# Two expert mixtures in blocks of two 64-row lanes, with the first layer norm moved to the front

### Which function is being tuned?

```python
x = x + tanh(g_xattn[0]) * L0_xattn(ctx, layernorm(x), ...)      # 64 recurrent steps
x = x + tanh(g_ffn[0])   * L0_ffn(layernorm(x), ...)
x = x + tanh(g_xattn[1]) * L1_xattn(layernorm(x), ctx, ctx, 0, mask)
x = x + tanh(g_ffn[1])   * L1_ffn(layernorm(x), ...)

# a mixture (L0: sigmoid scores, L1: softmax scores)
w, idx = top_k(scores, K); w = w / sum(w)
g, u = x @ Wg[e].T, x @ Wu[e].T                # for every expert e
out = sum over the chosen e of w * ((silu(g) * u) @ Wd[e].T)
out = out + (silu(x @ Sg.T) * (x @ Su.T)) @ Sd.T
```

### What was edited?

Both mixtures now cut a block of 128 rows into two lanes of 64 rows, each with an expert of its own; an expert's rows are rounded up to 64, and the number of blocks is 40 and 24. The first lane's matmuls read the expert's weights in its ring place. The second lane's weights are copied, block by block, into a fixed place: the first layer by VectorE in four chunks, the second by ScalarE. Both rings have five places, in one enlarged area of SBUF that also takes buffers of the recurrence. The loops over blocks are unrolled. The order of issue and landing of weights is shifted by one. The statistics of the first layer norm come ahead of the scaling chain, its application is placed between steps of that chain, and its transposes and the gate matmuls are interleaved and start earlier.

```diff
+        self.NS, self.TG = lanes, P // lanes
+        self.NB = -(-(NTOK * top // self.TG + E - 1) // lanes)
-MOES = [Moe("f0", 256, 4, 1, 0, 3), Moe("f1", 128, 2, 2, 8, 4)]
+MOES = [Moe("f0", 256, 4, 1, 0, 5, 2), Moe("f1", 128, 2, 2, 8, 5, 2)]
-        region = sb("region", [P, 3 * 4096])
+        region = sb("region", [P, 7 * 3072])
+        enc, encloc, pact, th = (aux(NU * B) for _ in range(4))      # parts of region, as lys, ws, cwh, ...
-        wexp = [weight_slots(0, 3 + 1, 256), weight_slots(0, 4 + 1, 128)]
+        wexp = [weight_slots(0, 5 + 1, 256), weight_slots(0, 5 + 1, 128)]
+        lane_up = [region[:, 18432:18432 + HC * 2 * mo.I].rearrange("p (c n) -> p c n", c=HC) for mo in MOES]
+        lane_down = [region[:, 20480:20480 + mo.IC * H].rearrange("p (c n) -> p c n", c=mo.IC) for mo in MOES]
 # SyncE: the ring of weights
                 for r in range(1, mo.R):
                     weights(r)
+                for r in range(1, mo.R - 1):
+                    landed(r)
                 for r in range(mo.R, E):
-                    landed(r - mo.R + 1)
                     weights(r)
-                for r in range(E - mo.R + 1, E):
-                    landed(r)
+                    landed(r - 1)
+                landed(E - 1)
 # VectorE: the front
             v.tensor_scalar(enc[:, :], bank[2][:, :], bacol[:, 0:1], None, ALU.add).then_inc(s["enc_used"], 1)
+            v.wait_ge(s["x_in"], 16 * NT)
+            for i in range(NT):
+                tile_stats(i)
+            layernorm_stats(1)
             for j in range(8):
                 v.wait_ge(s["cw_used"], j + 1)
 ...
+            layernorm_apply(1, range(0, 3))
             v.wait_ge(s["scale_mm"], 3)
 ...
+            layernorm_apply(1, range(3, NT))
             v.wait_ge(s["scale_mm"], 4)
 ...
-            v.wait_ge(s["x_in"], 16 * NT)
-            for i in range(NT):
-                tile_stats(i)
-            layernorm_stats(1)
-            layernorm_apply(1)
 # VectorE: experts
+                def copy_up(n):
+                    at = v.value_load(slot[0:1, 2 * n + 1:2 * n + 2], min_val=0, max_val=mo.R)
+                    v.wait_ge(q("w_use"), n + 1)
+                    for c in range(HC):
+                        if n > 0:
+                            v.wait_ge(s["mx_up_mm"], HC * (mo.past + n - 1) + c + 1)
+                        v.tensor_copy(lane_up[m][:, c, :], wexp[m][0][:, bass.ds(at, 1), c, :].rearrange("p x n -> p (x n)")).then_inc(s["mx_up_rdy"], 1)
                 def step(b, first=False):
                     if not first:
                         outer(b.next(-1))
+                    if b.n + 1 < mo.NB:
+                        copy_up(b.n + 1)
                     inner(b)
 # ScalarE: at the end of each step
+                def copy_down(n):
+                    at = c.value_load(slot[0:1, 2 * n + 1:2 * n + 2], min_val=0, max_val=mo.R)
+                    c.wait_ge(q("w_use"), n + 1)
+                    c.wait_ge(q("o_mm"), n + 4)
+                    c.copy(lane_down[m], wexp[m][1][:, bass.ds(at, 1), :, :].rearrange("p x c n -> p (x c) n")).then_inc(s["mx_down_rdy"], 1)
 # TensorE: the front
+            t.wait_ge(s["scale_in"], 3)
+            t.transpose(bank[3][0:1, 0:P], cscale[:, :], ident).then_inc(s["scale_mm"], 1)
+            turn_hidden(1, range(0, 4))
+            t.wait_ge(s["scale_in"], 4)
+            t.matmul(bank[3][:, P:P + 1], cn("ones", 1), crow[:, :], start=True, stop=True).then_inc(s["scale_mm"], 1)
+            turn_hidden(1, range(4, 6))
+            t.wait_ge(s["lys_in"], 16)
+            gates_ahead(0)
+            turn_hidden(1, range(6, NT))
+            for n in range(1, 4):
+                gates_ahead(n)
 # TensorE: the first layer of a block (the second layer likewise, with lane_down)
                     for c in range(HC):
-                        for x in range(NS):
-                            ins = t.matmul(bank[2 + b.par][x * TG:(x + 1) * TG, 0:2 * I], xgT[b.par][:, c, x * TG:(x + 1) * TG],
-                                           up[:, bass.ds(at[x], 1), c, :].rearrange("p x n -> p (x n)"), start=(c == 0), stop=(c == HC - 1))
-                    ins.then_inc(q("h_mm"), 1)
+                        t.matmul(bank[2 + b.par][0:mo.TG, 0:2 * I], xgT[b.par][:, c, 0:mo.TG],
+                                 up[:, bass.ds(at, 1), c, :].rearrange("p x n -> p (x n)"), start=(c == 0), stop=(c == HC - 1))
+                        t.wait_ge(s["mx_up_rdy"], HC * (mo.past + b.n) + c + 1)
+                        t.matmul(bank[2 + b.par][mo.TG:P, 0:2 * I], xgT[b.par][:, c, mo.TG:P], lane_up[m][:, c, :],
+                                 start=(c == 0), stop=(c == HC - 1)).then_inc(s["mx_up_mm"], 1)
```

More of the change, by code:

```diff
@@ L34 @@
 EPS = 1e-5
-TG = P
-NS = P // TG
 PSCALE = 1024.0
@@ L42, with __init__ @@
 class Moe:
-    def __init__(self, tag, inter, top, shared, early, slots):
+    def __init__(self, tag, inter, top, shared, early, slots, lanes):
         self.tag, self.I, self.K, self.shared = tag, inter, top, shared
@@ L66, in next @@
         return Turn(self.j, self.c + d)
-MOES = [Moe("f0", 256, 4, 1, 0, 3), Moe("f1", 128, 2, 2, 8, 4)]
+MOES = [Moe("f0", 256, 4, 1, 0, 5, 2), Moe("f1", 128, 2, 2, 8, 5, 2)]
+MOES[0].past, MOES[1].past = 0, MOES[0].NB
 NEG = -1e30
@@ L150, in build, with aux @@
         comb = sb("comb", [P, A])
-        region = sb("region", [P, 3 * 4096])
+        region = sb("region", [P, 7 * 3072])
+        taken = [12288]
+        def aux(words):
+            taken[0] += words
+            assert taken[0] <= 7 * 3072
+            return region[:, taken[0] - words:taken[0]]
+        enc, encloc, pact, th = (aux(NU * B) for _ in range(4))
+        lys = aux(HC * 4 * HS).rearrange("p (c n) -> p c n", c=HC)
+        shist = aux((L + 1) * B).rearrange("p (l b) -> p l b", b=B)
+        ahist = aux(L * B).bitcast(F16).rearrange("p (l q b) -> p l q b", l=L, q=2)
+        ws, wsr = aux(P + 4 * HS), aux(P + 4 * HS)
+        cwh = aux(8 * NG).bitcast(F16).rearrange("p (k j n) -> p k j n", k=2, j=8)
+        ws3 = aux(3 * (P + 4 * HS) // 2).bitcast(BF16).rearrange("p (k n) -> p k n", k=3)
         tr_f = region[:, 4096:8192]
@@ L248, in build @@
         wk = sb("wk", [P, NT, KM])
-        NBH = NS * NBM
+        NBH = max(mo.NS * mo.NB for mo in MOES)
         ne = sb("ne", [P, E])
@@ L283, in build @@
         ap_ = [encloc, pact]
-        aT = [x[:, :].rearrange("p (c t) -> p c t", c=4) for x in (enc, th)]
+        aT = [x.rearrange("p (c t) -> p c t", c=4) for x in (enc, th)]
         arec = [sb(f"arec{i}", [P, P]) for i in range(2)]
@@ L302, in build @@
         qk_rdy v_rdy as_mm  smx_rdy am_rdy aexp_rdy at_mm aT_rdy ao_mm ao_used attb_mm att_x exp_in""".split()
+        names += "mx_xt_rdy mx_up_mm mx_up_rdy mx_down_rdy mx_th_rdy mx_z_rdy mx_zt_mm mx_zt_rdy".split()
         for mo in MOES:
-            names += [f"{mo.tag}_{n}" for n in """hid_st logit_mm  act_done route_oh pos_mm  place_rdy low_rdy hot_mm w_ok w_use
-            list_rdy eb_rdy w_in0 w_in1 w_in2 w_in3 xg_in0 xg_in1 xt_mm xt_rdy h_mm th_rdy  z_rdy zt_mm zt_rdy o_mm ob_rdy ob_st0 ob_st1
-            sw_in sh_mm sh_th sh_z sh_zt sh_ztr sh_o sh_x yg_in0 yg_in1 yg_in2 yg_in3 yg_in4 yg_in5 yg_used""".split() if n != f"w_in{mo.R}"]
+            names += [f"{mo.tag}_{n}" for n in """hid_st logit_mm  act_done route_oh pos_mm  low_rdy hot_mm w_ok w_use
+            list_rdy eb_rdy w_in0 w_in1 w_in2 w_in3 w_in4 xg_in0 xg_in1 xt_mm o_mm ob_rdy ob_st0 ob_st1
+            sw_in sh_mm sh_th sh_z sh_zt sh_ztr sh_o sh_x yg_in0 yg_in1 yg_in2 yg_in3 yg_in4 yg_in5 yg_used""".split()]
         s = {n: sem(n) for n in names}
@@ L313, in build @@
                   (bacol[0:A, :], a["ba"]), (bacol[A:P, :], a["ba"]), (wafT[:, :], a["wafT"]), (convp[:, PAD:PAD + KW], a["convw"])]
-        WLOADS = [(gsb[:, :], a["gsb"]), (lys[:, :, :], a["lysT"]), (ws[:, :], a["ws"]),
+        PRE = [(0, 0), (1, 0), (0, 1), (1, 1)]
+        WLOADS = [(gsb[:, :], a["gsb"]), (ws[:, :], a["ws"]),
                   (lens_i[:, :], a["lens"]), (lsyT[UP, :], a["lsyT"]), (gyb[:, :], a["gyb"]), (yyT[:, :], a["yyT"]),
@@ L330, in _ @@
                 sp.dma_start(xres[:, i, :], a["x"][i * P:(i + 1) * P, :]).then_inc(s["x_in"], 16)
+            sp.dma_start(lys[:, :, :], a["lysT"]).then_inc(s["lys_in"], 16)
+            for dst, src in WLOADS[:3]:
+                sp.dma_start(dst, src).then_inc(s["w_in"], 16)
             sp.wait_ge(s["comb_rdy"], 1)
             sp.dma_start(comb_d[0:KWP, :], comb[0:KWP, :]).then_inc(s["comb_st"], 16)
-            for dst, src in WLOADS[:3]:
+            for dst, src in WLOADS[3:6]:
                 sp.dma_start(dst, src).then_inc(s["w_in"], 16)
@@ L339, in _ @@
                 sp.dma_start(tr_f[half * T:(half + 1) * T, :], windows).then_inc(s["toep_in"], 16)
-            for dst, src in WLOADS[3:]:
+            for dst, src in WLOADS[6:]:
                 sp.dma_start(dst, src).then_inc(s["w_in"], 16)
@@ L351, in mixture @@
```

(119 more changed lines are left out.)

35 lines of the change are left out of this document (10 added, 25 removed).

### What does the profiler show before the change?

The page is one execution under the profiler, slowest core; times in us unless marked ns, Lnnn a source line. Parts: engine busy times, 40 slices in busy tenths (PEclk is TensorE's granted clock), DMA queues, the critical chain, the costliest instruction groups (busy, mean ns, idle before and its releaser), DMA issues.

```text
span 1365.4 us, 35668 instructions
## 1 busy us (share of the span) xinstructions
PE 1106.8 (81%) x14151; PEld 732.5 (54%) x14152; DVE 631.6 (46%) x2200; ACT 383.5 (28%) x1222; POOL 202.1 (15%) x375
## 2 busy tenths in 40 slices
PE   3878777787878777881999999999677767898898
PEld 1577777776777777630445444444233343465653
DVE  5655555555555555447122222225858865421225
ACT  2322222222222222210222222221177831133321
POOL 0000000000000000000111111114622200021222
PEclk7755555555555555565899999999889989999999
DMA  7000000000000000021544464464400040186644
GB/s 201 22 3 3 3 3 3 3 3 3 3 3 3 3 3 3 4 107 52 218 138 138 138 215 138 166 234 131 139 0 0 0 152 26 48 270 223 207 136 125
DMA packets 38810, 111.67 MB, mean 82 GB/s; under 512 B 6485, under 2 KB 6869, under 8 KB 35990
## 3 DMA queue, kind: packets, MB, share of 16 engines
q1 hardware_dynamic: 17366, 56.29, 12.3%
q0 software_dynamic: 10080, 33.04, 8.6%
q10 hardware_dynamic: 11232, 20.45, 4.0%
HBM read 82.99 MB, written 26.77 MB: 80 GB/s over the span
## 4 chain that ended last, share of the span: by engine, by line
PE 51%; DVE 21%; issue 13%; ACT 7%; DMA 4%; SPq 1%; POOL 1%; POOLq 0%; DVEq 0%; ACTq 0%
PE bank L1304 15%; PE bank L1167 9%; PE bank L1319 7%; PE bank L1188 4%; DMA work<-hid_d,tli 3%; PE bank L1238 3%; PE bank L1291 2%; PE bank L1178 2%; DVE encloc L506 2%; DVE xres L786 2%; ACT pact L1060 2%; PE bank L1144 2%; ACT prob L978 2%; ACT tg L981 2%; DVE gsum L557 1%
## 5 line engine op out<-in xcount | busy, mean ns | idle before, releaser
L1304 PE MATMUL bank<-region,work 128*128 x624 | 235.9, 522 | 4.6 <-POOLq L891 4.6
L1304 PEld LDWEIGHTS bank<-region,work 128*128 128x128 f32 x624 | 115.9, 196 | 82.5 <-issue 75.1
L1167 PE MATMUL bank<-va,th 128*16 128x2 f32 x4096 | 126.4, 167 | 20.9 <-ACT th L976 20.9
L1167 PEld LDWEIGHTS bank<-va,th 128*16 128x16 f32 x4096 | 119.3, 103 | 39.5 <-ACT th L976 37.9
L750 DVE SCALAR_TENSOR_TENSOR ga<-gth,bank 128x256 f32<-128x256 f32 (+1 forms) x78 | 28.7, 368 | 240.0 <-ACT gth L1027 240.0
L895 POOL DMA_INDIRECT work<-hid_d,tli x78 | 73.9, 948 | 417.4 <-PE bank L1291 226.1
L1144 PE MATMUL bank<-al,region 128*128 128x16 f16 x2080 | 115.8, 175 | 19.9 <-DVE al L553 19.0
L1319 PE MATMUL bank<-region,zT 128*128 x250 | 120.6, 594 | 1.2 <-DVE zT L757 1.2
L1144 PEld LDWEIGHTS bank<-al,region 128*128 128x128 f16 x2080 | 105.4, 104 | 29.1 <-DVE al L553 27.4
L1146 PE MATMUL bank<-al,region 128*128 128x16 f16 x2080 | 106.7, 174 | 0.0
L1146 PEld LDWEIGHTS bank<-al,region 128*128 128x128 f16 x2080 | 102.2, 104 | 0.0
(11 more groups left out here) (244 smaller groups left out, 1634.7 us busy)
## 6 DMA issues: line engine op xcount, KB each, us to landing
y_d<-work ACTq DMA_DIRECT2D x78, 256.0 KB, 2.1
region<-in_w SPq DMA_DIRECT2D x16, 1024.0 KB, 5.2
region<-in_w SPq DMA_DIRECT2D x32, 512.0 KB, 5.1
hid_d<-hid SPq DMA_DIRECT2D x16, 256.0 KB, 3.9
region<-in_w SPq DMA_DIRECT2D x16, 256.0 KB, 4.8
region<-in_s SPq DMA_DIRECT2D x3, 1024.0 KB, 4.8
xres<-in_x SPq DMA_DIRECT2D x8, 256.0 KB, 4.2
region<-comb_d SPq DMA_DIRECT2D x2, 1024.0 KB, 9.9
```

Of the source, the lines that this page charges most:

```text
L1167: ins = t.matmul(EB[0:B, 2 * u:2 * u + 2], th[:, u * B:(u + 1) * B], va2[:, :], start=False, stop=(u == NU - 1))
L1304: ins = t.matmul(bank[2 + b.par][x * TG:(x + 1) * TG, 0:2 * I], xgT[b.par][:, c, x * TG:(x + 1) * TG], up[:, bass.ds(at[x], 1), c, :].rear ...
```

### How fast was the old version?

| what | before |
|---|---|
| time, median of 3 (lowest to highest) | 1367.88 us (1364.08 to 1370.51) |
| the profiled execution: its own time, its span | 1367.19 us, 1365.4 us |
| TensorE matmuls busy | 1106.8 us, 81% |
| VectorE, ScalarE, GpSimd busy | 631.6, 383.5, 202.1 us |
| share of the chain that ended last: TensorE, VectorE, ScalarE, DMA | 51%, 21%, 7%, 4% |
| granted TensorE clock, mean of the span | 0.761 |
| moved by DMA | 111.67 MB |

### Faster or slower?

The kernel now needs 4.3% less time.

The changed kernel takes 1308.82 us (median of four, 1308.34 to 1311.28), against 1367.7 us before; the ratio is 0.9574, with a 95% interval of 0.9549 to 0.9600. The profiled execution took 1308.34 us, its span 1306.5 us.

What follows compares the result with a forecast made beforehand. The prediction took TensorE to bound the two mixtures, with waits for gathered rows and weights added in the second. Its terms: 1367.9 - 29 - 27 - 6 + 3 = 1309 us, range 1282 to 1355.

Steps and rivals of the forecast that it cites:

- halves at once, fewer blocks: Both mixtures: 47 blocks become 40 and 31 become 24, with each block's two 64-column halves running at once on TensorE.
- The pace of 6.1 us a block: First mixture: a block takes 6.1 us, a little above 5.81, for changes between the column layouts.
- The first mixture's gain: First mixture: 40 x 6.1 = 244 against 47 x 5.81 = 273 us, so 29 us less.
- The second mixture: Partly bound by transfers, it keeps about 4.1 us a block: 24 x 4.1 = 98 against 125, 27 us less.
- The front: Start of the kernel: with layer norm ahead of the scaling chain, the recurrence begins about 6 us earlier.
- Routing: Routing stages: longer routing lists cost some 3 us.
- The copies: Second lane's weight copies run a block ahead on VectorE and ScalarE, idle for over half of a block; no cost added.
- The strongest rival: Halves run one after another: first mixture 439 us, whole about 1545 us; slower by over 0.5% was given 0.11.

### Why was the prediction right?

The time forecast was 1309 us, and 1308.8 us was measured. The main mechanism was right; that the sum came out so close is luck, as its terms missed by up to 6.5 us, some too large and some too small.

**The main cause: halves at once, fewer blocks.** With rows rounded up to 64 and not 128, the mixtures need 40 and 24 blocks in place of 47 and 31, and a block's two 64-column lanes run on TensorE at the same time: passes of the two lanes start 0.01 us apart, and the next pair follows 0.43 us later, the time of one full-width pass. Going back to 128-row blocks of one expert, with the rest of the change in place, costs 39 us: 1347.8 against 1308.8 us, of the 58.9 us gained in all. Of the rest, the front is worth 9.9 us, and the new ring of weights 8.8 us (taken back from the kernel with 128-row blocks). The forecast took the two halves at once from the attention's 32-column matmuls, eight passes in 0.43 us where one after another would have needed 0.86, and that reading was right. The Trainium skill, TensorEngine Tiling (Array Packing), section Key Properties, states that different tiles can execute their weight loads and matmuls in parallel; the trace agrees, with the 0.01 us between the starts.

**The pace of 6.1 us a block** in the first mixture was measured at 6.11, against 5.81 before. Of the 0.30 us, 0.10 lie at the end of the second layer and 0.16 between the transposes and the first pair, where full-width and half-width matmuls meet. The Trainium skill, TensorEngine Tiling (Array Packing), section Key Properties, states that a change of tiling mode drains TensorE; that fits where the time lies, but the trace does not separate a drain from other costs of the edge.

**The first mixture's gain** was forecast at 29 us, 40 blocks of 6.1 us against 47 of 5.81, and is 22.5 us. The step that failed is this product, which prices blocks and no start. From the first gather to the first matmul of a block 6.0 us passed before, and 12.2 us after; with one lane and the same ring it was 6.0. That accounts for the miss: 47 x 5.81 - 40 x 6.11 - 6.2 = 22.5. A block of two lanes starts when the weights of both lanes' experts are there. Here the second expert's transfer left at 644.9 us, 5.8 us after the first gather, and TensorE sat idle for 6.0 us until GpSimd passed on the word of landed weights. Sending it off earlier was not tried.

**The second mixture** was forecast to keep about 4.1 us a block. Counted from its first block's first matmul, it is 94.7 / 24 = 3.95 after, and 126.1 / 31 = 4.07 before; from the first gather, its gain is 30.8 and not 27 us. That the pace hardly moved is luck too, as the forecast had no term for the ring of weights. With 128-row blocks, the five places and the new order of landings alone bring a block from 4.00 to 3.62 us, and two lanes bring it back up to 3.95. The ring so takes 11 us out of this mixture (129.2 to 118.1 us), as GpSimd's waits for landed weights fall from 51.5 to 9.9 us; the lanes take the other 17.4 us (118.1 to 100.7). The first mixture gains nothing from the ring (with 128-row blocks, 286.2 us on the new ring and 284.5 on the old one), though GpSimd waited for weights there too, 24.8 us before the change. What sets the two apart is how long TensorE was idle: before the change it was busy for 277.4 of 284.9 us in the first mixture, and for 111.4 of 131.5 us in the second.

**The front** was forecast 6 us shorter, without a working, and the recurrence starts 7.9 us earlier. Nothing of it is lost later: with the front alone in the old order the kernel took 1318.7 us, 9.9 more. The gate matmuls end 10.7 us earlier (43.7 in place of 54.4 us), but now TensorE waits 3.7 us behind them for VectorE. **Routing** was forecast 3 us longer and is 2.3 us longer. **The copies** of the second lane's weights were forecast to be free. That is nearly so: TensorE was busy for 238.6 us in 240 us of the first mixture, and in the whole kernel its waits for the copies come to 5.1 us (4.4 for ScalarE's, 0.7 for VectorE's).

Summed as measured: 22.5 + 30.8 + 7.9 - 2.3 = 58.9 us, where 29 + 27 + 6 - 3 = 59 were forecast. The first mixture's missing 6.5 us were made up by 3.8 us of the second, 1.9 of the front and 0.7 of routing.

**The strongest rival**, halves one after another at about 1545 us, did not come about. (Its first mixture, 439 us, adds 195 us to the forecast; where the other 41 come from was not said.) What losing the pairs costs can be seen from the order of the matmuls: with all of lane one ahead of lane two, four passes of each layer ran without a partner, a block took 7.87 us and the kernel 1396.4 us, in one run.

### What carries over to other kernels?

Where rows come in uneven groups, two half-width matmuls with different weights can take the place of one full-width one at almost the same time, so that the unit of rounding halves; price the half-width passes from some narrow matmul in the trace, and price the start apart from the pace, as a block that needs two experts waits for both. Whoever changes a ring's depth along with the tiling should look at who waits for landed data before the change: of the two stages that showed such waits here, only the one where TensorE itself sat idle before (20.1 of 131.5 us, against 7.5 of 284.9) gained. And alternate the two halves in the program: four passes of one lane ahead of four of the other cost 9 us, all eight ahead 88 us, each in one run.

### What did the runs show of the hardware?

In these traces TensorE does not start matmuls strictly in the order of the program when they go to different column halves. With eight passes of lane one in front, lane two's first pass started together with lane one's fifth, ahead of lane one's sixth to eighth (740.87 us against 741.30, 741.73 and 742.16); with four in front it started 0.02 us after the first, ahead of the other three. So three waiting passes were overtaken in both runs. That it is three at most rests on the run with eight in front alone; with four there were no more to overtake. The Trainium skill, TensorE: Matmul & The Clock Gate, section The mechanism, says that matmuls start and end in program order without reordering; here the measurement differs, for starts on different column halves, and the measurement decides. A 64-column pass alone takes 0.43 us, the same as one of 128 columns, so that a half without a partner saves nothing.
